# Second attention with the keys on the partitions, sums of the exponentials as a matrix product

## The edit

The second attention is turned round. Keys are on the partitions of the score tile and 512 queries on its columns; a step is one chunk of 128 keys for a pair of heads and half of the queries (16 groups of head pair and half x 16 chunks = 256 steps). The keys' integers, in three copies, are now a second stack (`ki_stack`), and the queries are held as floats in three bf16 parts (`q_stage`); spare rows of both carry the row's shift and the inverse key scale, so that the matmul subtracts the row maximum and the exponential's scale is the key's. The maximum is still found from the old product with queries on the partitions, one reduction per two banks (128x1024 to 128x2). The rounded exponentials, bf16, go straight into the value matmul as its moving side, so the transposes and the copies out of PSUM are gone. The sums of the unrounded exponentials are a matmul with a column of ones, fp32, of 512 columns, four of them in every second step, into four strips of 32 partitions; the value matmuls use the same four strips. Per group the strips are folded, transposed and divided. The loop over the steps is written out in full instead of a hardware loop of 8 turns.

In the diff a removed body is left out where it stands in full in the listing above. Semaphores, functions that only count places in the look ring (`looks_before`, `turn_place`, `out_place`, `look_place`) and declarations are cut.

```diff
@@ keys1_block
-                    for n in range(TB):
-                        pe.wait_ge(stacked, b * TB + n + 1)
+                    pe.wait_ge(ints_staged, b + 1)
+                    for n in range(2 * TB):
+                        pe.wait_ge(stacked, b * 2 * TB + n + 1)
-                            hp, kt = 2 * n + j // KT, j % KT
+                            hp, kt = 2 * (n % TB) + j // KT, j % KT
-                                                stage[:, at:at + 2, :, :].rearrange("p h a d -> p (h a d)"),
+                                                (stage, stage_int)[n // TB][:, at:at + 2, :, :].rearrange("p h a d -> p (h a d)"),
...
-                    for n in range(TB):
-                        act.wait_ge(turned, b * TB + n + 2)
-                        act.activation(sh.k_stack[:, 2 * n:2 * n + 2, bass.ds(b * KEYS, KEYS)],
+                    act.wait_ge(ints_ready, b + 1)
+                    act.wait_ge(turned, b * 2 * TB + 1)
+                    act.activation(stage_int[:, :, 0:3, :], scaled[:, :, :].unsqueeze(2).to_broadcast([P, KH, 3, HD]),
+                                   ACT.Copy).then_inc(ints_staged, 1)
+                    for n in range(2 * TB):
+                        act.wait_ge(turned, b * 2 * TB + n + 2)
+                        pair = 2 * (n % TB)
+                        act.activation((sh.k_stack, sh.ki_stack)[n // TB][:, pair:pair + 2, bass.ds(b * KEYS, KEYS)],
...
-                dve.wait_ge(stage_set, 1)
+                dve.memset(stage_int[:, :, 3, :], 0.0).then_inc(stage_set, 1)
+                dve.memset(sh.v_int[:, :, :, HD:], 0.0).then_inc(stage_set, 1)
+                dve.wait_ge(stage_set, 3)
+                dve.sem_inc(ints_staged, 1)
...
+                    dve.wait_ge(ints_staged, b + 1)
-                    step(dve.tensor_tensor(scaled[:, :, :], scaled[:, :, :], over(scale), ALU.mult))
-                    dve.wait_ge(turned, b * TB + 1)
-                    step(dve.tensor_copy(stage[:, :, 0, :], scaled[:, :, :]))
-                    step(dve.tensor_tensor(parts[:, :, :], scaled[:, :, :], stage[:, :, 0, :], ALU.subtract))
+                    dve.sem_inc(ints_ready, 1)
+                    dve.tensor_copy(sh.k_scale[:, bass.ds(b * KT, KT), :], scale[:, :].rearrange("p (k h) -> p k h", k=KT))
+                    step(dve.tensor_tensor(keys[:, :, :], scaled[:, :, :], over(scale), ALU.mult))
+                    dve.wait_ge(turned, b * 2 * TB + 1)
+                    def thrice(tile):
+                        return tile[:, :].unsqueeze(2).to_broadcast([P, KH, 3])
+                    step(dve.tensor_copy(stage_int[:, :, 3, 0:3], thrice(inverse)))
+                    step(dve.tensor_tensor(rest[:, :], inverse[:, :], stage_int[:, :, 3, 0], ALU.subtract))
+                    step(dve.tensor_copy(stage_int[:, :, 3, 3:6], thrice(rest)))
+                    step(dve.tensor_tensor(stage_int[:, :, 3, 6:9], thrice(rest), stage_int[:, :, 3, 3:6], ALU.subtract))
+                    step(dve.tensor_copy(stage[:, :, 0, :], keys[:, :, :]))
+                    step(dve.tensor_tensor(parts[:, :, :], keys[:, :, :], stage[:, :, 0, :], ALU.subtract))
...
-                vstep(dve.tensor_scalar(sh.v_int[:, :, :], values[:, :, :], MAGIC, -MAGIC, ALU.add, ALU.add))
+                vstep(dve.tensor_scalar(sh.v_int[:, :, :, 0:HD], values[:, :, :].rearrange("p k (h d) -> p k h d", h=H),
+                                        MAGIC, -MAGIC, ALU.add, ALU.add))
@@ queries1_block
-                step(dve.memset(stage[:, :, 3, :], 0.0))
+                step.each((dve.memset(stage[:, :, 3, :], 0.0), dve.memset(sh.q_stage[:, :, 3, :], 0.0)))
...
+                    now, parts = queries[:, own, :], sh.q_stage[:, own, :, :]
+                    step(dve.tensor_scalar(now, now, MAGIC, -MAGIC, ALU.add, ALU.add))
+                    step(dve.tensor_tensor(now, now, scale.unsqueeze(2).to_broadcast([P, TH // 2, HD]), ALU.mult))
+                    step(dve.tensor_copy(parts[:, :, 0, :], now))
+                    step(dve.tensor_tensor(now, now, parts[:, :, 0, :], ALU.subtract))
+                    step(dve.tensor_copy(parts[:, :, 1, :], now))
+                    step(dve.tensor_tensor(parts[:, :, 2, :], now, parts[:, :, 1, :], ALU.subtract))
@@ attention1_block (its whole body is replaced; the removed lines are those of the listing above)
+    PAIRS, HALF = H // 2, NT // 2
+    GROUPS = 2 * PAIRS
+    CHUNKS = NK
+    UNITS = HALF * NK * P // 512
+    STEPS = GROUPS * CHUNKS
+    AHEAD = CHUNKS + 5
+    QW = HALF * P
+    EXPS, ROUNDED = 4, 4
+    TURN_AT, OUT_AT, TAKE_AT = 14, 6, 3
+        exps = [sb(f"exps{i}", [P, 2, QW]) for i in range(EXPS)]
+        rounded = [sb(f"rounded{i}", [P, 2, QW], BF16) for i in range(ROUNDED)]
+        q_now = [sb(f"q_now{i}", [P, QW], BF16) for i in range(2)]
+        most = [sb(f"most{i}", [P, HALF, 2, UNITS // HALF]) for i in range(2)]
+        top, shift, rest = (sb(n, [P, HALF, 2]) for n in ("top", "shift", "rest"))
+        taken, recip, ln255 = sb("taken", [P, QW]), sb("recip", [P, HALF, 2]), sb("ln255", [P, 1])
+        sum_col, fold = sb("sum_col", [P, ROW]), sb("fold", [P, 2 * ROW])
+        look = [ctx.enter_context(nc.psum_tensor(f"look{i}", [P, 2, 512], F32)) for i in range(2)]
+        score = [ctx.enter_context(nc.psum_tensor(f"score1_{i}", [P, 512], F32)) for i in range(2)]
+        out = [ctx.enter_context(nc.psum_tensor(f"out1_{i}", [P, 512], F32)) for i in range(2)]
...
+                def look_scores(n):
+                    (p, half), at = pair_half(n // UNITS), look_place(n)
+                    t, kc = half * HALF + n % UNITS // KT, n % KT
+                    if at >= 2:
+                        pe.wait_ge(look_read, at - 1)
+                    for h in range(2):
+                        rows = slice(64 * h, 64 * h + 64)
+                        last = pe.matmul(look[at % 2][:, h, :], sh.q_stack[rows, t * PAIRS + p, :],
+                                         sh.k_stack[rows, p, kc * 512:(kc + 1) * 512], start=True, stop=True)
+                    last.then_inc(look_done, 1)
+                def turn_queries(group):
+                    (p, half), at = pair_half(group), turn_place(group)
+                    pe.wait_ge(look_read, at - 1)
+                    pe.wait_ge(shift_set, 5 * group + 5)
+                    bank = look[at % 2][:, 0, 0:QW // 2].bitcast(BF16)
+                    for t in range(HALF):
+                        row = (half * HALF + t) * H + 2 * p
+                        last = pe.transpose(bank[:, t * P:(t + 1) * P],
+                                            sh.q_stage[:, row:row + 2, :, :].rearrange("p h a d -> p (h a d)"),
+                                            sh.ident_bf[:, :])
+                    last.then_inc(look_done, 1)
+                def fold_out(group):
+                    at = out_place(group)
+                    pe.wait_ge(look_read, at - 1)
+                    pe.wait_ge(out_taken, group + 1)
+                    for t in range(HALF):
+                        last = pe.matmul(look[at % 2][:, 0, t * 2 * ROW:(t + 1) * 2 * ROW], taken[:, t * P:(t + 1) * P],
+                                         fold[:, :], start=t == 0, stop=True, skip_group_check=True)
+                    last.then_inc(look_done, 1)
+                def scores(step, h):
+                    group, c = step // CHUNKS, step % CHUNKS
+                    if step:
+                        pe.wait_ge(exp_done, 2 * step - 1 + h)
+                    if c == 0 and h == 0:
+                        pe.wait_ge(look_read, turn_place(group) + 1)
+                    rows = slice(64 * h, 64 * h + 64)
+                    pe.matmul(score[h][:, :], sh.ki_stack[rows, group % PAIRS, c * P:(c + 1) * P],
+                              q_now[group % 2][rows, :], start=True, stop=True).then_inc(score_done, 1)
+                def sums(first):
+                    group = first // CHUNKS
+                    pe.wait_ge(exp_done, 2 * first + 4)
+                    if first % CHUNKS == 0 and group >= 2:
+                        pe.wait_ge(out_taken, group - 1)
+                    for i in range(2):
+                        for h in range(2):
+                            rows = slice((2 * i + h) * ROW, (2 * i + h + 1) * ROW)
+                            last = pe.matmul(out[group % 2][rows, :], sum_col[:, :],
+                                             exps[(first + i) % EXPS][:, h, :],
+                                             start=first % CHUNKS == 0, stop=False, skip_group_check=True)
+                    last.then_inc(sums_done, 1)
+                def weigh(first):
+                    group, c = first // CHUNKS, first % CHUNKS
+                    pe.wait_ge(round_done, first + 2)
+                    for i in range(2):
+                        for h in range(2):
+                            rows = slice((2 * i + h) * ROW, (2 * i + h + 1) * ROW)
```

(191 more changed lines are left out.)

144 lines of the change are left out of this document (8 added, 136 removed).

## The program it belongs to

```python
def _fq_sym(x, axis):
    s = jnp.maximum(jnp.max(jnp.abs(x), axis=axis, keepdims=True) / 127.0, 1e-08)
    return jnp.clip(jnp.round(x / s), -127.0, 127.0) * s

def _fq_unsigned(x, axis):
    s = jnp.maximum(jnp.max(x, axis=axis, keepdims=True) / 255.0, 1e-08)
    return jnp.clip(jnp.round(x / s), 0.0, 255.0) * s

def _L1_xattn_ref(x, cond, Wq, bq, Wkv, bkv, Wp, bp):
    B, N, C = x.shape                                # 4, 256, 256; cond has 4 x 512 keys
    H, hd = (16, 16)
    q = (x @ Wq + bq).reshape(1, B * N, H, hd)       # all 1024 queries see all 2048 keys
    kv = (cond @ Wkv + bkv).reshape(1, -1, 2, H, hd)
    k, v = (kv[:, :, 0], kv[:, :, 1])
    q = _fq_sym(jnp.transpose(q * scale, (0, 2, 1, 3)), axis=-1)
    k = _fq_sym(jnp.transpose(k, (0, 2, 1, 3)), axis=-1)
    v = _fq_sym(jnp.transpose(v, (0, 2, 1, 3)), axis=2)
    attn = jax.nn.softmax(jnp.einsum('bhqd,bhkd->bhqk', q, k), axis=-1)
    attn = _fq_unsigned(attn, axis=-1)
    out = jnp.einsum('bhqk,bhkd->bhqd', attn, v)
    return jnp.transpose(out, (0, 2, 1, 3)).reshape(B, N, C) @ Wp + bp
```

## Where the time went without the edit

| | us |
|---|---|
| time, median of 3 runs (lowest to highest) | 1346.95 (1343.58 to 1350.23) |
| time of the profiled execution | 1345.5 |
| its span | 1343.8 |
| TensorE matmuls busy | 1066.0 (79% of the span) |
| VectorE busy | 962.8 (72%) |
| ScalarE busy | 779.8 (58%) |
| GpSimd busy | 511.3 (38%) |
| first to last matmul of the second attention's look-ahead | 634.1 to 1133.8 |

### Its profile

How to read it: one execution, slowest core, us unless ns; L and a number is a source line. 1 busy time by engine, 2 the same in 40 slices (tenths; PEclk the granted TensorE clock), 3 DMA queues, 4 the chain that set the end, 5 groups by cost and what they waited for, 6 DMA issues and landing times. The chain is left out here.

```text
span 1343.8 us, 29790 instructions
## 1 busy us (share of the span) xinstructions
PE 1066.0 (79%) x9581; PEld 811.5 (60%) x9686; DVE 962.8 (72%) x1933; ACT 779.8 (58%) x1234; POOL 511.3 (38%) x533
## 2 busy tenths in 40 slices
PE   2799954799999993645788888888888888479993
PEld 1555534589999982534455555555555555468992
DVE  6222246568888757996689899899998998746874
ACT  1466621137777511222598989889898988113760
POOL 5366623500000041211366666556565664331004
PEclk9899985799999996876899999999999999679997
DMA  3766661327777520100000000000000000133983
GB/s 141 193 171 172 174 213 59 122 71 224 224 225 226 172 60 31 47 0 1 1 2 0 0 0 0 0 0 0 0 0 0 0 0 0 47 118 96 273 258 94
DMA packets 81978, 114.75 MB, mean 85 GB/s; under 512 B 9488, under 2 KB 52112, under 8 KB 81552
## 3 DMA queue, kind: packets, MB, share of 16 engines
q1 hardware_dynamic: 78144, 104.78, 26.6%
q0 software_dynamic: 3072, 8.39, 1.9%
q10 hardware_dynamic: 720, 1.06, 0.2%
HBM read 87.98 MB, written 26.21 MB: 85 GB/s over the span
## 5 line engine op out<-in xcount | busy, mean ns | idle before, releaser
L1586 POOL TENSOR_SCALAR rounded_a<-exps_a 128x1024 f16<-128x1024 f32 x256 | 270.2, 1055 | 188.9 <-ACT exps_a L1606 156.3
L1628 DVE TENSOR_REDUCE most_a<-look 128x1 f32<-128x512 f32 x522 | 334.0, 680 | 7.9 <-PE look L1496 4.8
L1606 ACT ACTIVATE exps_a<-score,offset_a,q_scale 128x1024 f32<-128x1024 f32 x258 | 307.9, 1202 | 2.8 <-PE score L1496 2.8
L1496 PE MATMUL look<-k_stack,queue_a 128*128 128x512 bf16 x473 | 168.2, 393 | 54.4 <-DVE most_a L1628 48.5
L1526 PEld LDWEIGHTS turn_a<-ident_half,rounded_a 128*128 128x128 f16 x2056 | 132.8, 98 | 88.0 <-issue 37.2
L1526 PE MATMUL turn_a<-ident_half,rounded_a 128*128 128x128 f16 x2056 | 158.7, 221 | 18.2 <-DVE turned_a L1675 12.0
L1617 ACT ACTIVATE turned_a<-turn_a 128x1024 bf16<-128x1024 f16 x128 | 131.1, 1024 | 55.6 <-PE turn_a L1526 55.6
L1496 PE MATMUL score<-k_stack,queue_a 128*128 128x512 bf16 x460 | 143.6, 384 | 4.0
L978 POOL DMA_INDIRECT xn_f<-expert_rows_out,place_f x16 | 15.5, 972 | 300.9 <-DMA expert_rows_out<-rows_out_f 296.6
L1675 DVE TENSOR_SCALAR turned_a<-turn_a 128x1024 bf16<-128x1024 f16 x128 | 88.4, 691 | 51.6 <-PE turn_a L1526 51.6
L1518 PEld LDWEIGHTS out_a<-v_int,turned_a 128*128 128x128 bf16 x2064 | 88.2, 96 | 47.9 <-DVE raw_a L1648 2.6
(11 more groups left out here) (297 smaller groups left out, 2580.7 us busy)
## 6 DMA issues: line engine op xcount, KB each, us to landing
weights_raw_f<-in_gu_f SPq DMA_DIRECT2D x125, 256.0 KB, 2.9
weights_raw_f<-in_d_f SPq DMA_DIRECT2D x125, 128.0 KB, 3.3
keys<-flat_k_halves SPq DMA_DIRECT2D x40, 256.0 KB, 4.8
rows_in_f<-expert_rows_in SPq DMA_DIRECT2D x34, 256.0 KB, 3.3
expert_rows_out<-rows_out_f SPq DMA_DIRECT2D x32, 256.0 KB, 3.3
flat_k_halves<-flat_k SPq DMA_DIRECT2D x20, 256.0 KB, 2.4
queries<-flat_q_halves SPq DMA_DIRECT2D x80, 64.0 KB, 2.5
expert_rows_in<-blank_o SPq DMA_DIRECT2D x1, 4608.0 KB, 14.9
```

The lines of the kernel that those rows point to most:

```text
L1496: return pe.matmul(bank[:, j * 512:(j + 1) * 512], queue[:, h, :], sh.k_stack[:, h // 2, c * HK + j * 512:c * HK + (j + 1) * 512], start=T ...
L1586: pool.tensor_scalar(rounded[n % 4][:, :], exps[n % 4][:, :], 1.0, SHIFT, ALU.mult, ALU.add).then_inc(round_done, 1)
L1606: act.activation(exps[n % 4][:, :], score[c][:, :], ACT.Exp, bias=offset[:, h % SLOTS, :], scale=sh.q_scale[:, tile_of(t, n) * H + h, :], ...
L1628: dve.tensor_reduce(most[:, n // 2 % 2, at:at + 1], look[:, j * 512:(j + 1) * 512], AX.X, ALU.max).then_inc(most_done, 1)
```

## Measured

The kernel now needs 36.6% more time.

The kernel with the change takes 1840.25 us (median of 10 runs, 1836.55 to 1846.85) against 1346.82 us before, measured beside it: ratio 1.3657, 95% interval 1.3629 to 1.3686. It is slower by 493 us; 1272 us was forecast, with a range of 1225 to 1335.

What follows compares the result with a forecast made beforehand. TensorE was taken to bound the second attention at 1.42 us per step, 363 us, 133 us less than before; about 62 us were given back. 1347 - 133 + 62 = 1276 us; forecast 1272, range 1225 to 1335 us.

Steps and rivals of the forecast that it cites:

- 1.06 us for GpSimd: Second attention, per new step: GpSimd's estimated time of 1.06 us, beside 1.2 us each for ScalarE and VectorE.
- TensorE decides: Second attention's new steps: TensorE, not ScalarE, VectorE or GpSimd, sets the time; two steps need 2.3 to 2.7 us.
- 1.42 us per step: Second attention: length taken for each of 256 new steps, 363 us in all, 133 us less than before.
- The rival named for a slower kernel: New steps: granted clock falls to half, TensorE needs some 640 us, time about 1550 us; slower by over 0.5%: chance 0.13.
- 1.2 us for ScalarE, half of 1202 ns each: Second attention, per new step: two exponentials of 512 columns, each taken as half of 1202 ns, 1.2 us together.
- A quartet of 512 columns some 0.8 us: TensorE's sums in the new steps: four overlapping fp32 strip matmuls of 512 columns take some 0.8 us.
- the quartet of 256 columns: Read from old fp32 matmuls into strips: a quartet of 256 columns costs 0.4 us, so the four strips overlap.
- 133 us, less 15 to 20 us for groups and drain: Second attention: steps gain 133 us; turning, folding and the drain at the end give back 15 to 20 us.
- 2.3 to 2.7: TensorE's us per two new steps: sums 0.8, four scores 0.85, looks 0.4 to 0.85, values 0.2.
- Given back: Costs set against the gain: first maximum, turning, folding and drain, queries' stage, keys' stage; in all about 62 us.
- The longer wait for the first maximum: Start of second attention: 16 reductions needed before the first exponential, about 24 us against 7 before.
- 27 us was forecast: Keys' stage: second stack, its copies and small steps, some 15 us; queries' stage: six more VectorE operations per half, 12 us.

## Review

### Why the prediction was wrong

**The cause.** The forecast was a gain of 75 us, to 1272 us, and the change cost 493 us. The main cause is GpSimd's rounding of the exponentials. Written as + M - M in one tensor-scalar operation, 128x1024 takes 3.63 us; the old rounding, x 1.0 + 1024, took 1.05 us. GpSimd became the engine that sets each of the 256 steps: its roundings start 3.71 us apart, it is busy 904 of 910 us, and it idles only 10.2 us ahead of 256 roundings. With the rounding alone put back to a multiplication and an addition, as before the change, it took 1045 ns and the kernel 1355.6 us (its results are then not the reference's: the rounded numbers carry an offset of 1024, in coarse bf16 steps); with the output type alone put back to f16, 3629 ns and 1843.1 us.

**The step that failed: "1.06 us for GpSimd".** The sum gave GpSimd 1.06 us per step, behind TensorE's 1.42, and so no part in the time. The 1.06 us was read from the row of the old rounding, whose shape and place are the same but whose operation is another. The diff shows the new pair, and no row of the kernel before has two chained additions on GpSimd. VectorE does the pair without a penalty, 0.69 us for 128x1024 in the keys' and queries' stages, which was no ground for GpSimd. With 3.63 us for the step, the same sum gives 1347 - 496 + 256 x 3.63 + 62 = 1842 us, and 1840 was measured. That it comes so near is in part luck: a step was 3.71 us, 20 us more in all, and the costs outside the steps were 43 us instead of 62. The forecast's next step, "TensorE decides", fell with the rounding.

The forecast would have failed without the slow rounding too. With the fast rounding (a multiplication and an addition) the kernel took 1355.6 us, outside the range of 1225 to 1335 and 0.66% slower than before (0.44 to 0.88%), where a gain was forecast. The second step that failed is the 1.42 us per step, below.

**What the runs show of the slow pair.** A subtraction as second operation is as slow (3629 ns). Splitting the pair into two operations, each x 1.0 and one addition, takes 2 x 1.045 us, and the kernel 1518.3 us. GpSimd's other pair, a minimum and a maximum in the first attention, takes 1.23 us, so two operations are not slow as such:

```profile
L522 POOL TENSOR_SCALAR probs<-probs,exp_max_now,exp_min 128x1024 f32<-128x1024 f32 x64 | 78.0, 1226 | 70.4 <-ACT probs L650 70.3
```

Why the pair is slow stays open. Every fast rounding here multiplies by exactly 1.0, and no run tried another factor. The Trainium skill, "GPSIMD Engine Reference", section "Performance pitfalls for Q7 kernels", says of kernels written for this engine's own cores that a chain of dependent fp32 operations costs 4 cycles per element. The slow pair takes 3.63 us for 1024 elements of a partition, 3.54 ns each, which at the 1.2 GHz that the Trainium skill gives for this engine ("GPSIMD Engine Reference", section "Specifications") is an estimate of 4.25 cycles, near that figure. But a multiplication followed by an addition is a chain of two as well and took 1.0 ns per element, so the figure alone does not explain the difference; whether the built-in operation computes the two pairs in different ways, no run here shows.

**The rival named for a slower kernel, the granted clock falling to half because TensorE works on half its rows or strips.** The clock did fall, to a mean of 0.64 of the 2.4 GHz level, between that and the 1.2 GHz level, but it did not cause the loss: GpSimd, which hardly waited for anybody, set the step. TensorE waited up to 3.7 us for a rounding. The clock followed the length of a step: 0.64 at 3.71 us, 0.81 at 2.44 us (the rounding in two operations), 1.00 at 1.81 us, with the same matmuls on half rows and strips. It is not settled what decides it: with a fast rounding and the sums narrowed from 512 to 64 columns it was 0.70, though nothing waited for a slow GpSimd there. The loss was forecast as possible, with the wrong mechanism.

**"1.2 us for ScalarE, half of 1202 ns each".** An exponential of 512 columns measured 0.776 us. Neighbours overlap a little: 512 of them occupy 370 us, 1.44 us per step. Halving a duration halves its fixed part too. The profile before would have shown it: 128x512 without operand columns takes 0.59 us, 128x1024 takes 1.02 us without and 1.20 us with two of them.

```profile
L650 ACT ACTIVATE probs<-score 128x1024 f32<-128x1024 f32 x64 | 63.8, 1023 | 27.4 <-PE score L549 27.4
L1085 ACT ACTIVATE rows_hi_f<-up_f 128x512 fp32r<-128x512 f32 x32 | 18.9, 591 | 2.5 <-PE up_f L1031 2.5
```

With the scale as a constant it took 0.686 us, so one column costs 0.09 us. The Trainium skill, "ScalarE: Activation LUTs", section "What ACT_TABLE_LOAD costs", gives about 93 ns for each such operand; the run agrees.

**"A quartet of 512 columns some 0.8 us".** The strips do overlap, as forecast, but the count was misread: an fp32 matmul leaves two records (1024 of them for 512 calls), so the eight records in the first attention were one quartet of strips and not two. There the quartet of 256 columns took 0.57 us to the start of the scores (154.19 to 154.76), not 0.4. At full clock the sums, a quartet of 512 columns, take 1.0 us, not 0.8. In the kernel with the fast rounding the timeline (start, us, instructions) reads:

```profile
907.52 0.39 PE L1572 MATMUL score<-q_now_a,ki_stack 64*128 64x512 bf16 x1
...
907.83 1.06 PE L1584 MATMUL out<-exps_a,sum_col_a 128*32 128x512 f32 x8
...
908.83 0.39 PE L1572 MATMUL score<-q_now_a,ki_stack 64*128 64x512 bf16 x1
...
909.25 1.45 ACT L1689 ACTIVATE exps_a<-score,ln_a,k_scale 128x512 f32<-128x512 f32 x2 [0.45 <-PE score L1572]
```

**The step of 1.42 us.** With the fast rounding a step was 1.81 us, the old one 1.88. From first exponential to the end of the attention that is 467.7 us against 496.2 us, a gain of 28 us where 133 us, less 15 to 20 us for groups and drain, was forecast. Both engines needed more than their terms. In 400 us of these steps TensorE is busy 326 us, which is 2.95 us per two steps where 2.3 to 2.7 was forecast, and ScalarE 323 us, 1.46 us per step where 1.2 was. Neither is full: in 410 us ScalarE idles 79 us ahead of exponentials, 59 of them for scores. With the exponential 90 ns shorter the kernel took 1338.8 us, 17 us less, where 43 us of ScalarE's work had gone. That the chain goes round through both engines, since the score banks are single, fits this but no run changed the banks. How much the sums between two scores cost is open too.

**Given back.** The longer wait for the first maximum was right, 27.2 us against 7.3 us (24 against 7 forecast). Keys and queries together got 10.3 us longer up to the first reduction, where 27 us was forecast. Up to the rounding of the values the keys' stage got 5.1 us longer (97.6 against 92.5), where 15 was forecast; from there to VectorE's last operation on the queries 12.7 us longer (33.0 against 20.3), where 12 was; and from that to the first reduction 7.6 us shorter (1.4 against 9.0), which was in no term; there, before the change, TensorE's first look waited 4.5 us for GpSimd's copy of queries, which is gone. Another 10.7 us, in stages that the change does not touch, was in no term either, and its cause is open. All six variants have it, at 5 to 12 us, and in all seven traces of the new program 5 to 7 us of it are there at VectorE's first copy of the context (28.0 us before, 33.5 to 34.8 us).

### What to carry to other kernels

A duration belongs to an operation, not to a place: when a diff keeps the shape and the engine of an instruction but changes its arithmetic, it has no row yet, and on an engine that the new pipeline gives little slack a factor of three decides everything. Before moving a rounding to GpSimd, write it so that no two additions are chained in one operation; one addition after a multiplication by 1.0, even twice, was faster. It did not make this change a gain: with the rounding in two operations the kernel took 1518.3 us against 1346 before. And scale a duration by slope and fixed part, never by halving.

### What was unexpected of the hardware

- GpSimd, 128x1024 fp32: multiplication and addition 1.05 us; addition and addition, or addition and subtraction, 3.63 us. For the pair of additions bf16 and f16 outputs are alike, and for multiplication and addition too (1.045 and 1.055 us).
- Less TensorE work lowered its clock. With the sums cut from 512 to 64 columns in fourteen of sixteen chunks, all else as with the fast rounding, the granted clock in the steps was 0.70 instead of 1.00, with the matmuls at either of two lengths (0.39 and 0.60 us), and nothing was gained: 1358 to 1382 us in four runs against 1352 to 1365 us in eight. The Trainium skill, "TensorE: Matmul & The Clock Gate", section "Part 1: The HAM clock gate (the "warmup" mystery)", says that the clock gate follows how busy the engine has been, with 1.2 and 2.4 GHz as its two levels. The trace agrees on the levels. That the engine was less busy cannot be read from the profile's busy time, which grows with the longer matmuls: 162 of 180 us at 0.70, 326 of 400 us at 1.00.
